# A transformer layer on one core: projection, second norm, router and scatter of three batches placed inside the attention's steps

## Chip, cores, metric

One of the eight cores of a Trainium2 chip runs the kernel. The metric is the device time in microseconds (us) of the core, median of the runs shown. The names of the engines: PE (TensorE, matrix products), DVE (VectorE), ACT (ScalarE), POOL (GpSimd), SP (the queue that issues most transfers).

## What is computed

Cut to what matters. Four batches of 1024 tokens with 128 channels pass a state-space mixer, a normalisation, an attention of 16 heads of 8 channels, and a mixture of four experts in which each token goes to the one expert with the largest logit.

```python
x = layernorm(x + mixer(x))                      # x1, (4, 1024, 128)
h = layernorm(x) ; h = conv3(h) ; q, k, v = split(h @ attn_w) ; rope(q), rope(k)
p = softmax(causal(q @ k.T / sqrt(8)))           # 16 heads of 8
x = x + (p @ v) @ proj_w                         # x2
h = layernorm(x) ; expert = argmax(h @ router_w)
x = x + silu(h @ wv[expert][:, :512]) * (h @ wv[expert][:, 512:]) @ proj[expert]
out = layernorm(x)
```

## The kernel before, in words

Everything is written out by hand: each engine has one program in order, and semaphores (`s_...`) are the only coupling. What stands in front of an instruction on its own engine delays it.

**Stages.** The mixer, first norm, convolution and projections of q, k and v come first, two batches at a time (to about 180 us). Then comes the attention in steps, then a stretch that prepares the experts' input, then the experts: 35 tiles of 128 sorted rows.

**Attention steps.** A head group is four heads of one batch; there are 16, numbered n = 0 to 15. Each group needs three passes: the maxima of its scores (PE computes scores, DVE reduces them: `max_pair`, `reduce_unit`, 40 units, `MAXU`), the exponentials (PE computes transposed scores again with the maximum folded in, ACT exponentiates: `exp_unit`, 20 units, `EXPU`), and the weighting of the values (`weigh`). Step n holds the maxima of group n, the first 12 exponential units of group n-1 (`HEAD`) and the last 8 of group n-2 (`TAILU`), and the weighting one turn behind. A step is ten turns (`TURNS`): in a turn PE does two maxima units, two exponential units, two more maxima units, at some turns a transpose (of the maxima at turn 1, of the output halves at turns 2 and 7), and the weighting of two units. Steps 16 and 17 have no maxima left; step 17 has only the last 8 exponential units.

**PSUM.** Banks 5 to 7 are a ring for score units of the maxima and for the transposed maxima and output halves (`PLACES`, `ring_bank`). Banks 0 and 1, and 2 and 3, are two pairs that exponential units take in turn; PE may write a pair again when ACT has read it. Bank 4 sums the weighted values.

**The output halves.** `copy_out` (ACT) copies a half from bank 4, `turn_out` (PE) transposes it, and DVE's `normalise` (L1307 to L1314) takes the reciprocal of 16 denominators and multiplies, twice a step, into `o_all`.

**The stretch behind.** The places `AT_O`, `AT_P`, `AT_Z`, `AT_L`, `AT_R` put five units of each batch beside steps 16 and 17 and behind them: `turn_o` transposes the batch's attention output, `project` multiplies with `proj_w`, `turn_normal` transposes the normalised rows, `logits` multiplies with the router, `count_before` sums ranks over partitions. Between them DVE adds x1 (`add_and_normalise`), takes moments with bn_stats, merges their halves, takes an inverse root in 13 small chained steps (`inverse_root`), normalises; `pick_experts` and `choose_rows` are chains of small steps as well. POOL adds x1 and x2 (L1582), then issues eight indirect DMAs a batch (L1588) that scatter the rows sorted by expert. SP loads the experts' tiles (L602) when all scatters have landed.

POOL's only work in the attention is `values`, a copy of a group's values into a padded tile.

The lines that set the order on PE in a step:

```python
for k in (2 * i, 2 * i + 1):
    if k < TAILU and tail:
        exp_unit(lo, lo_g, HEAD + k)
    if k >= TAILU:
        exp_unit(hi, hi_g, k - TAILU)
if maxima:
    max_pair(n, mb, g, 2 * i + 1)
if at is not None:
    beside(at + 2 * i)
    beside(at + 2 * i + 1)
```

## Time and profile before

| what | value |
|---|---|
| median of 3 runs | 896.98 us (896.33 to 901.05) |
| profiled execution, its own time | 896.37 us |
| its span, first to last instruction | 894.4 us |
| PE busy, share of the span | 756.0 us, 85% |
| DVE | 643.4 us, 72% |
| ACT | 408.3 us, 46% |
| POOL | 131.0 us, 15% |
[...]
| chain that ended last, by engine | PE 66%, DVE 18%, issue 6%, ACT 3%, POOL 2% |

Busy time of PE is from modelled ends of matmuls, and includes time in which a started group of products waits. [...] Shares of the span are averages over stages that differ, so the stages have to be read apart.

### The profile page before, as it was taken

What the parts mean: (1) busy time and instruction counts of PE and PEld (TensorE: products, weight loads), DVE (VectorE), ACT (ScalarE), POOL (GpSimd) and SP (SyncE); (2) the same over time, 40 slices, a digit from 0 to 9 for tenths busy, and PEclk for the clock granted to TensorE, in tenths of its full rate; (3) what the DMA queues carried; (4) which work ended last, traced back from release to release, by engine and by line L of the source; (5) the groups of instructions that cost most, each with busy time, mean ns of one, the idle gap of its engine ahead of it and who ended that gap; (6) DMA issues with size and microseconds to landing.
All of it is one profiled execution on the core that took longest, in us unless ns stands there. A gap on an engine that the chain in (4) does not pass through costs nothing.

```text
span 894.4 us, 16444 instructions
## 1 busy us (share of the span) xinstructions
PE 756.0 (85%) x6104; PEld 445.3 (50%) x6104; DVE 643.4 (72%) x1512; ACT 408.3 (46%) x541; POOL 131.0 (15%) x128
## 2 busy tenths in 40 slices
PE   2666976688999999999999999999977651899992
PEld 1642752345555555554555555555544451466661
DVE  4667478587888888888888888888635654266675
ACT  2111112502666666666666666666634220455550
POOL 4103402310000000000000000000104416013333
PEclk9787997855999999999999999999968755899997
DMA  4012401542066311221123212300001103312200
GB/s 140 1 48 60 128 0 51 173 106 49 2 121 107 61 26 33 51 51 36 20 49 51 45 27 33 51 3 3 3 1 48 48 12 130 96 31 73 63 22 23
DMA packets 21897, 46.39 MB, mean 52 GB/s; under 512 B 5545, under 2 KB 14684, under 8 KB 19776
## 3 DMA queue, kind: packets, MB, share of 16 engines
q1 hardware_dynamic: 18912, 38.04, 19.0%
q0 software_dynamic: 2656, 6.31, 2.1%
q10 hardware_dynamic: 256, 1.05, 0.4%
q8 instruction: 48, 0.79, 0.4%
q14 instruction: 25, 0.20, 0.1%
HBM read 28.72 MB, written 15.95 MB: 50 GB/s over the span
## 4 chain that ended last, share of the span: by engine, by line
PE 66%; DVE 18%; issue 6%; ACT 3%; POOL 2%; ACTq 1%; DMA 1%; SPq 1%; POOLq 0%; DVEq 0%
PE ps L741 14%; PE ps L793 13%; PE ps L953 7%; DVE mx L1296 6%; PE ps L766 6%; PE ps L614 6%; PE ps L751 5%; PE ps L972 3%; PE ps L773 3%; PE ps L688 3%; DVE mxb L1296 3%; POOL h_sorted L1588 1%; PE ps L858 1%; PE ps L843 1%; DVE hc L1254 1%
## 5 line engine op out<-in xcount | busy, mean ns | idle before, releaser
L1084 ACT ACTIVATE pT<-ps 128x1024 f32<-128x1024 f32 (+1 forms) x320 | 283.4, 939 | 174.7 <-PE ps L773 126.3
L1296 DVE TENSOR_REDUCE mx<-ps 128x1 f32<-128x512 f32 (+2 forms) x448 | 265.8, 647 | 53.0 <-PE ps L751 32.8
L741 PE MATMUL ps<-ks,qs 64*128 64x512 f32 (+3 forms) x768 | 208.9, 443 | 13.3 <-DVE mx L1296 4.6
L741 PEld LDWEIGHTS ps<-ks,qs 64*128 64x128 f32 x768 | 101.1, 195 | 153.0 <-DVE mx L1296 96.2
L793 PE MATMUL ps<-pT,vs 128*32 128x512 f32 (+3 forms) x1536 | 160.7, 507 | 0.1
L766 PE MATMUL ps<-qs,ks 64*128 64x512 f32 (+3 forms) x768 | 127.7, 390 | 1.2 <-ACT pT L1084 1.2
L1296 DVE TENSOR_REDUCE mxb<-ps 128x2 f32<-128x256 f32 (+2 forms) x192 | 106.8, 598 | 17.9 <-PE ps L751 11.7
L751 PE MATMUL ps<-mask_q,half_b 64*128 64x128 bf16 (+1 forms) x768 | 87.4, 250 | 0.0
L766 PEld LDWEIGHTS ps<-qs,ks 64*128 64x128 f32 x768 | 69.9, 191 | 16.8 <-issue 9.1
L1569 POOL COPY vs<-v_all 128x288 f32<-128x288 f32 x16 | 7.3, 459 | 430.9 <-PE ps L793 430.8
L953 PE MATMUL ps<-w_exp,hT_t 128*128 x140 | 67.6, 606 | 1.5 <-ACT hT_t L1117 1.5
L773 PE MATMUL ps<-mask_k,half_b 64*128 64x128 bf16 (+1 forms) x768 | 65.7, 244 | 0.0
L793 PEld LDWEIGHTS ps<-pT,vs 128*32 128x32 f32 x1536 | 33.7, 109 | 37.6 <-issue 21.5
L688 PE MATMUL ps<-hc,w_qk 128*128 128x512 f32 x32 | 26.1, 963 | 27.2 <-DVE hc L1254 19.1
L1596 POOL DMA_INDIRECT out_dram<-sum_row,h_row x35 | 34.6, 987 | 96.9 <-DVE sum_row L1490 90.8
L1449 DVE TENSOR_TENSOR act_v<-ps,gate 128x512 f32<-128x512 f32 x35 | 24.2, 690 | 33.2 <-PE ps L953 32.9
L751 PEld LDWEIGHTS ps<-mask_q,half_b 64*128 64x128 bf16 x768 | 34.2, 99 | 16.7 <-issue 9.6
L1588 POOL DMA_INDIRECT h_sorted<-zz,dest x32 | 31.0, 969 | 70.7 <-DVE dest L1402 61.9
L1124 ACT ACTIVATE gate<-ps 128x512 f32<-128x512 f32 x35 | 20.9, 597 | 41.3 <-PE ps L953 41.3
L972 PE MATMUL ps<-w_exp,act_T 128*128 x280 | 37.2, 276 | 1.1 <-DVE sum_row L1456 1.0
L972 PEld LDWEIGHTS ps<-w_exp,act_T 128*128 128x128 f32 x280 | 34.0, 192 | 1.5 <-issue 1.5
L953 PEld LDWEIGHTS ps<-w_exp,hT_t 128*128 128x128 f32 x140 | 24.4, 195 | 19.9 <-issue 19.9
(194 smaller groups left out, 810.7 us busy)
## 6 DMA issues: line engine op xcount, KB each, us to landing
qs<-q_parts SPq DMA_DIRECT2D x60, 128.0 KB
ks<-k_parts SPq DMA_DIRECT2D x120, 64.0 KB
h_row<-h_sorted SPq DMA_DIRECT2D x35, 128.5 KB, 2.1
q_parts<-part SPq DMA_DIRECT2D x8, 512.0 KB
k_parts<-part SPq DMA_DIRECT2D x8, 512.0 KB
xt<-in_L_attn_x_dram SPq DMA_DIRECT2D x4, 512.0 KB, 4.5
w_exp<-in_L_ffn_expert_wv_dram SPq DMA_DIRECT2D x4, 512.0 KB, 8.7
w_exp<-n_L_ffn_expert_proj_dram SPq DMA_DIRECT2D x4, 256.0 KB, 9.6
```

What stands on the lines that cost most here:

```text
L614: return nc.tensor.transpose(out_, in_, ident[0:k, 0:k])
L688: last = mm(ps[:, 4 * u + at + h, :], w[:, k * D:(k + 1) * D], hc[u][:, 512 * h:512 * h + 512], start=True, stop=True)
L741: last = mm(ps[:, ring_bank(n, 2 * k + r), a * nk:(a + 1) * nk], qs[g][rows(h, KZ), h // 2, t * P:(t + 1) * P], ks[g][rows(h, KZ), h // 2, ...
L751: last = mm(o, half_b[rows(r, 64), c, :], mask_q[rows(r, 64), c, :].unsqueeze(1).broadcast_to([64, m, P]), start=False, stop=(c == 1), ski ...
L766: last = mm(ps[:, pair + bank, col:col + nq], ks[g][rows(h, KZ), h // 2, j * P:(j + 1) * P], qs[g][rows(h, KZ), h // 2, q0:q0 + nq], start ...
L773: last = mm(o, half_b[rows(r, 64), c, :], mask_k[rows(r, 64), c, :].unsqueeze(1).broadcast_to([64, m, P]), start=False, stop=(c == 1), ski ...
L793: last = mm(ps[VW * h:VW * h + VW, OBANK, q0 - 512 * half:512], vs[par][:, j, h, :], pT[u % 4][:, at:at + nq], start=(j == 0), stop=(j == ...
L953: mm(ps[:, 2 * s2 + v, :], hT_t[s2][:, :], w_exp[:, e, v * DFF:(v + 1) * DFF], start=True, stop=True).then_inc(s_gv, 1)
L972: last = mm(ps[:, YBANK, 0:D], act_T[k % 2][:, f, :], w_exp[:, e, at:at + D], start=(f == 0), stop=(f == FT - 1))
L1084: A(pT[k % 4][:, 0:w].rearrange("p (r q) -> p r q", r=2), ps[:, pair:pair + 2, 0:w // 2], ACT.Exp, scale=SCALE).then_inc(s_ex, 1)
L1296: V.tensor_reduce(to[:, heads[0] % 2, at:at + m, col], ps[:, ring_bank(n, idx), 0:m * nk].rearrange("p (h k) -> p h k", h=m), AX_X, ALU.ma ...
L1588: G_.indirect_dma_start(out=h_sorted, out_offset=bass.IndirectOffsetOnAxis(ap=dest[:, b, r:r + 1], axis=0), in_=zz[b % 2][:, r, :], in_off ...
```

## The change

Three parts.

1. **Units in the steps.** The five PE units of batches 0 to 2 are placed behind the weighting of given turns (`BESIDE`): for batch b, `turn_o` and `project` in step 4b+6 at turns 1 and 4; `turn_normal`, `logits` and `count_before` in step 4b+8 at turns 0, 2 and 8. Each takes a PSUM pair out of the same alternation as the exponential units (`PAIRED`, `PAIR`, `take_pair`). ACT copies each result out (`x2`, `lgc`, `rkc` are SBUF copies of projection, logits and rank sums). DVE's part is cut into pieces behind the four reductions of a turn (`beside(n, i)`): moments, merging, root, row numbers, choice of the expert, offsets, rows. Batch 3 stays behind the steps.
2. **Division once a batch.** ACT copies each transposed half with its denominators back into `v_all` (`keep_half`), twice a step. Once a batch DVE inverts all 128 x 128 denominators (`invert_batch`) and POOL multiplies (`normalise_batch`). For batch 3 DVE divides 12 heads, then 4 (`normalise_last`).
3. **POOL.** It adds x1 to the projection and x1 to x2, normalises the rows with eight tensor_scalar instructions (`normal`), and scatters batches 0 and 1 inside the steps (of n = 9 and 13), batch 2 behind them. `zz`, `x2`, `turned_c` and the small tiles are now single and lie beside the attention's tiles.

```diff
-        AT_O = (0, 5, 15, 30)
...
-        BANK_O, BANK_P, BANK_L, BANK_R = (6, 6, 6, 0), (6, 6, 6, 2), (6, 6, 6, 4), (7, 7, 7, 5)
+        BESIDE = {}
+        for b in range(NB - 1):
+            first = 4 * b + 6
+            BESIDE[first, 1] = TURN_O, b
+            BESIDE[first, 4] = PROJECT, b
+            BESIDE[first + 2, 0] = TURN_N, b
+            BESIDE[first + 2, 2] = LOGITS, b
+            BESIDE[first + 2, 8] = RANKS, b
...
+        PAIRED += [(what, NB - 1) for what in (TURN_O, PROJECT, TURN_N, LOGITS, RANKS)]
+        PAIR = {u: 2 * (i % 2) for i, u in enumerate(PAIRED)}
+        BEFORE = {u: PAIRED[i - 2] for i, u in enumerate(PAIRED) if i > 1}
```

PE:

```diff
+            def take_pair(unit):
...
+                if what == "exp":
+                    pe.wait_ge(s_ex, NEU * b + BEFORE[unit][2] + 1 + EX_CREDIT)
+                elif what == TURN_O:
+                    pe.wait_ge(s_oca, b + 1)
+                elif what == PROJECT:
+                    pe.wait_ge(s_opc if b < NB - 1 else s_x2, b + 1)
+                elif what == TURN_N:
+                    pe.wait_ge(s_h2, b + 1)
...
             def exp_unit(n, g, idx):
...
-                pe.wait_ge(s_ex, NEU * n + idx - 1 + EX_CREDIT)
+                take_pair(("exp", n, idx))
...
             def step(n, mb, g, maxima=True, tail=True, head=True):
...
-                    if at is not None:
-                        beside(at + 2 * i)
-                        beside(at + 2 * i + 1)
...
+                    if (n, i) in BESIDE:
+                        beside(*BESIDE[n, i])
```

ACT:

```diff
+            def keep_half(n, half, bank):
+
+                act.wait_ge(s_ot, 2 * n + half + 1 + OT_CREDIT)
+                g = n % HG
+                A(v_all[:, n // HG, 4 * half:4 * half + 4, 4 * g:4 * g + 4, :],
+                  ps[:, bank, :].rearrange("p (t h d) -> p t h d", t=4, h=4)[:, :, :, 0:VC], ACT.Copy).then_inc(s_on, 1)
...
+                elif what == PROJECT:
+                    act.wait_ge(s_pj, b + 1)
+                    if b > 0:
+                        act.wait_ge(s_zz, b)
+                        act.wait_ge(s_acc, b)
+                    A(x2[:, :, :].rearrange("p r d -> p (r d)"), banks(at, 2), ACT.Copy).then_inc(s_opc, 1)
...
+                    if k % 2 == 1 and (n, k // 2) in BESIDE:
+                        beside(*BESIDE[n, k // 2])
```

DVE:

```diff
-                    if idx == AFTER_0 and tail:
-                        normalise(n - 2, b, (g + 2) % 4, 0, ring_bank(n, OUT_0))
-                    if idx == AFTER_1 and tail:
-                        normalise(n - 2, b, (g + 2) % 4, 1, ring_bank(n, OUT_1))
...
+            def invert_batch(b):
+                dve.wait_ge(s_on, 2 * HG * (b + 1))
+                if b > 1:
+                    dve.wait_ge(s_ob, b - 1)
+                invert(b, slice(0, NH), s_inv)
...
+            def beside(n, i):
+
+                for b in range(NB - 1):
+                    d, at = n - (4 * b + 6), (n - (4 * b + 6), i)
+                    if at == (0, 8):
+                        dve.wait_ge(s_x2, b + 1)
+                    if at in ((0, 8), (0, 9)):
+                        moments(2 * i - 16, 2 * i - 14)
+                    if at in ((1, 0), (1, 1)):
+                        moments(2 * i + 4, 2 * i + 6)
+                    if at == (1, 2):
+                        merge()
+                    if d == 1 and 3 <= i <= 5:
+                        root(5 * i - 15, min(5 * i - 10, ROOT_STEPS), b)
+                    if at == (1, 6):
+                        number_rows(b)
+                    if at == (2, 4):
+                        dve.wait_ge(s_lgc, b + 1)
+                        first_choice(lgc[:, :, :])
+                    if at == (2, 5):
+                        next_choice(1)
+                        next_choice(2)
+                    if at == (2, 6):
+                        next_choice(3)
+                        count_rows()
+                    if at == (3, 0):
+                        dve.wait_ge(s_rkc, b + 1)
+                        offsets(rkc[:, 0, :], rkc[:, 1, :])
+                    if at == (3, 1):
+                        choose_rows(b)
...
             for n in range(4 * NB):
...
+                step(n, n % HG, tail=(n > 1))
+                if n % HG == 1 and n > HG:
+                    invert_batch(n // HG - 1)
```

POOL:

```diff
+            def normal(b):
+                pool.wait_ge(s_rt, b + 1)
+                if b > 0:
+                    pool.wait_ge(s_scat, 16 * CH * b)
+                for r in range(CH):
+                    last = G_.tensor_scalar(zz[:, r, 0:D], x2[:, r, :], mvc[:, r, 0:1], scc[:, 1, r:r + 1],
+                                            ALU.subtract, ALU.mult)
+                last.then_inc(s_zz, 1)
...
+                if n % HG == 2 and b >= 0:
+                    normalise_batch(b)
...
                 values(n, n // HG, n % HG)
+                if n % HG == 2 and b >= 0:
+                    add_residual(b)
+                if n % HG == 3 and b >= 0:
+                    normal(b)
+                if n % HG == 1 and b >= 1:
+                    scatter(b - 1)
```

How this moves instructions, at three places. First PE, step 6 around the end of turn 4, before and then with the change. L766 and L806 are score products of an exponential unit, L741 and L763 those of a maxima unit, L793 and L833 the weighting, L773 and L813 masks:

```order
L766 MATMUL ps<-qs_104,ks_105 128x512 x2
L773 MATMUL ps<-mask_k,half_b 128x128 x4
L741 MATMUL ps<-ks_107,qs_106 128x512 x2
L793 MATMUL ps<-pT_114,vs_110 32x256 x4
L793 MATMUL ps<-pT_115,vs_110 32x128 x4
L741 MATMUL ps<-ks_107,qs_106 128x512 x2
L766 MATMUL ps<-qs_104,ks_105 128x384 x2
```

```order
L806 MATMUL ps<-qs_104,ks_105 128x512 x2
L813 MATMUL ps<-mask_k,half_b 128x128 x4
L763 MATMUL ps<-ks_107,qs_106 128x512 x2
L833 MATMUL ps<-pT_114,vs_110 32x256 x4
L833 MATMUL ps<-pT_115,vs_110 32x128 x4
L880 MATMUL ps<-w_proj,turned_c 128x128 x8
L763 MATMUL ps<-ks_107,qs_106 128x512 x2
L806 MATMUL ps<-qs_104,ks_105 128x384 x2
```

The projection (L880) now stands between the weighting of turn 4 and the first maxima pair of turn 5; nothing else changed place.

Second DVE, step 7, turns 2 to 6, before and then with the change (L1296 and L1362 are the reductions of the maxima):

```order
L1296 TENSOR_REDUCE mx_119<-ps 128x1 x8
L1310 RECIPROCAL rden_125<-ps 128x16
L1313 TENSOR_TENSOR o_all<-ps,rden_125 128x4x32
L1296 TENSOR_REDUCE mx_119<-ps 128x1 x4
L1296 TENSOR_REDUCE mxb_121<-ps 128x2 x2
L1296 TENSOR_REDUCE mx_119<-ps 128x1 x4
L1296 TENSOR_REDUCE mxb_121<-ps 128x2 x2
L1296 TENSOR_REDUCE mx_119<-ps 128x1 x4
```

```order
L1362 TENSOR_REDUCE mx_119<-ps 128x1 x4
L1408 TENSOR_SCALAR hvc<-mvc 128x8
L1410 TENSOR_SCALAR scc<-hvc 128x8
L1412 TENSOR_SCALAR hvc<-hvc 128x8
L1414 TENSOR_SCALAR scc<-scc 128x8
L1416 TENSOR_TENSOR hvc<-scc 128x8
L1362 TENSOR_REDUCE mxb_121<-ps 128x2 x2
L1362 TENSOR_REDUCE mx_119<-ps 128x1 x2
L1418 TENSOR_TENSOR hvc<-hvc 128x8
L1420 SCALAR_TENSOR_TENSOR scc<-hvc,scc 128x8
L1416 TENSOR_TENSOR hvc<-scc 128x8
L1418 TENSOR_TENSOR hvc<-hvc 128x8
```

The reciprocal and product of the output half are gone, and pieces of the inverse root stand between the reductions.

Third POOL, from the staging copy of group 6 on, before and then with the change:

```order
L1569 COPY vs_110<-v_all 128x32x9
L1569 COPY vs_111<-v_all 128x32x9
L1569 COPY vs_110<-v_all 128x32x9
L1569 COPY vs_111<-v_all 128x32x9
L1569 COPY vs_110<-v_all 128x32x9
```

```order
L1699 TENSOR_TENSOR o_all<-v_all,rden_125 128x1024
L1693 COPY vs_110<-v_all 128x32x9
L1706 TENSOR_TENSOR x_130<-x_130,x 128x1024
L1713 TENSOR_TENSOR zz<-x,x_130 128x8x128
L1693 COPY vs_111<-v_all 128x32x9
L1720 ISA
L1720 TENSOR_SCALAR zz<-x_130,mvc,scc 128x128 x8
L1693 COPY vs_110<-v_all 128x32x9
L1693 COPY vs_111<-v_all 128x32x9
L1729 DMA h_sorted<-zz,dest 17408x257 x8
```

Division, two additions, eight row normalisations and eight indirect DMAs now stand between the staging copies.

## Rows read from the trace of the kernel before

**Rows 1.** Stretches: step 14, the stretch behind step 15; busy us and count of each engine
```profile
core 0: us, PE busy (x) PEld busy (x) DVE busy (x) ACT busy (x) POOL busy (x), PEclk, DMA share, GB/s
579.40:608.20 28.80, 28.53 (x303) 14.92 (x299) 24.72 (x48) 18.81 (x23) 0.46 (x1) 1.00 0.01 3
636.90:763.40 126.50, 77.11 (x514) 54.46 (x510) 60.94 (x260) 36.81 (x43) 40.45 (x36) 0.70 0.13 45
```

**Rows 2.** Groups by line, DVE, 579.4 to 608.2 (step 14)
```profile
line engine op names shapes xcount | busy us, mean ns | idle before us <-releasers
L1296 DVE TENSOR_REDUCE mx<-ps 128x1 f32<-128x512 f32 (+3 forms) x28 | 16.6, 647 | 3.0 <-PE ps L751 1.7 <-PE ps L741 1.2
L1296 DVE TENSOR_REDUCE mxb<-ps 128x1 f32<-128x512 f32 (+3 forms) x13 | 7.4, 604 | 0.9 <-PE ps L751 0.5
...
L1310 DVE RECIPROCAL rden<-ps 128x16 f32<-128x16 f32 x2 | 0.5, 248 | 0.0
```

**Rows 3.** Groups by line, ACT, the same step
```profile
L1084 ACT ACTIVATE pT<-ps 128x1024 f32<-128x1024 f32 (+2 forms) x20 | 17.7, 939 | 9.6 <-PE ps L773 6.7 <-PE ps L766 2.8
L1061 ACT ACTIVATE oT<-ps 128x512 f32<-128x512 f32 x2 | 1.2, 600 | 0.4 <-PE ps L793 0.4
```

**Rows 4.** Timeline, turn 8 of step 13: start, length, engine, line, tiles, count
```profile
573.77 0.50 PE L741 MATMUL ps<-ks,qs 64*128 64x512 f32 x2
574.59 0.96 PE L741 MATMUL ps<-ks,qs 64*128 64x512 f32 x2
...
574.31 2.48 DVE L1296 TENSOR_REDUCE mx<-ps 128x1 f32<-128x512 f32 x4 [0.34 <-PE ps L741]
```

**Rows 5.** Timeline, PE, units of the stretch behind, at full clock
```profile
637.57 1.09 PE L614 MATMUL ps<-cst,o_all 128*128 128x128 f32 x8
...
640.56 4.09 PE L843 MATMUL ps<-w_proj,turned_c 128*128 128x128 f32 x16
...
691.28 1.95 PE L858 MATMUL ps<-w_router,turned_c 128*128 128x4 f32 x16
```

**Rows 6.** Timeline, DVE: merging, choice, first and last step of an inverse root
```profile
677.85 0.17 DVE L1154 TENSOR_TENSOR hvc<-stc 128x8 f32<-128x8 f32 x1
...
693.27 0.19 DVE L1378 TENSOR_REDUCE lmax<-ps 128x8 f32<-128x32 f32 x1 [6.46 <-PE ps L858]
...
695.09 0.40 DVE L1389 TENSOR_TENSOR_SCAN incl<-pick,zero 128x8 f32<-128x8 f32 x4
...
728.30 0.17 DVE L1334 TENSOR_SCALAR hvc<-mvc 128x8 f32<-128x8 f32 x1
...
730.58 0.17 DVE L1341 SCALAR_TENSOR_TENSOR scc<-hvc,scc 128x8 f32<-128x8 f32 x1
```

**Rows 7.** Timeline, DVE, turns 4 to 6 of step 13
```profile
563.51 0.76 DVE L1296 TENSOR_REDUCE mxb<-ps 128x2 f32<-128x256 f32 x2 [0.18 <-PE ps L751]
564.58 2.50 DVE L1296 TENSOR_REDUCE mx<-ps 128x1 f32<-128x512 f32 x4 [0.31 <-PE ps L741]
567.21 1.29 DVE L1296 TENSOR_REDUCE mxb<-ps 128x2 f32<-128x512 f32 x2
568.73 0.69 DVE L1296 TENSOR_REDUCE mx<-ps 128x1 f32<-128x512 f32 x1 [0.23 <-PE ps L741]
```

**Rows 8.** Source line of a reciprocal of eight elements: ns min/median/max
```profile
L1246 DVE RECIPROCAL sc<-sc x4: 190/194/196, 56.0 to 139.9; 128x8 f32<-128x8 f32 x4
```

**Rows 9.** Timeline, DVE and POOL at 679 us
```profile
678.78 3.07 DVE L1334 TENSOR_SCALAR hvc<-mvc 128x8 f32<-128x8 f32 x1
...
679.42 2.38 POOL L1582 TENSOR_TENSOR zz<-x,x 128x1024 f32<-128x1024 f32 x1
```

**Rows 10.** Stretches with and behind the logits of batch 1
```profile
691.30:694.50 3.20, 3.20 (x29) 2.19 (x28) 1.06 (x6) 1.61 (x2) 0.00 (x0) 1.00 0.00 0
694.60:696.00 1.40, 1.40 (x15) 0.90 (x11) 0.82 (x7) 1.17 (x2) 0.00 (x0) 0.54 0.00 0
```

**Rows 11.** Timeline, batch 3: output turned, ranks ready, first scatter
```profile
716.61 1.91 PE L614 MATMUL ps<-cst,o_all 128*128 128x128 f32 x8
...
744.07 0.17 DVE L1402 CAST dest<-rank 128x8 uint32<-128x8 f32 x1
...
747.40 0.98 POOL L1588 DMA_INDIRECT h_sorted<-zz,dest  x1 [0.28 <-POOL zz L1582]
```

More of the change, by code:

```diff
@@ L925, in _ @@
             turn_out(4 * NB - 1, 1)
-            for at in range(LAST, AT_END):
-                beside(at)
+            for what in (TURN_O, PROJECT, TURN_N, LOGITS, RANKS):
+                beside(what, NB - 1)
             pe.wait_ge(s_experts, 16 * 2 * NE)
@@ L1316, in step @@
-            def step(n, g, b, tail=True):
-                for idx in range(NMU):
-                    if idx == 0 and tail:
-                        dve.wait_ge(s_mt, n - 1)
-                    reduce_unit(n, g % 2, idx)
-                    if idx == AFTER_0 and tail:
-                        normalise(n - 2, b, (g + 2) % 4, 0, ring_bank(n, OUT_0))
-                    if idx == AFTER_1 and tail:
-                        normalise(n - 2, b, (g + 2) % 4, 1, ring_bank(n, OUT_1))
-                combine(n, g % 2)
@@ new lines, in step @@
+            def step(n, g, tail=True):
+                for idx in range(NMU):
+                    if idx == 0 and tail:
+                        dve.wait_ge(s_mt, n - 1)
+                    reduce_unit(n, g % 2, idx)
+                    if idx % 4 == 3:
+                        beside(n, idx // 4)
+                combine(n, g % 2)
+            V.memset(zero8[:, :], 0.0)
+            V.memset(count[:, :], 0.0)
+            for n in range(4 * NB):
+                step(n, n % HG, tail=(n > 1))
+                if n % HG == 1 and n > HG:
+                    invert_batch(n // HG - 1)
@@ new lines, in _ @@
+            for i in range(TURNS):
+                beside(4 * NB, i)
+            normalise_last(0)
+            for i in range(2):
+                beside(4 * NB + 1, i)
+            dve.wait_ge(s_es, NEU * (4 * NB - 2))
+            chain.link(V.memset(zrow[:, :, :], 0.0))
+            V.tensor_copy(zrow[:, :, 2 * D:DR].bitcast(U32), con(C_IDZ, 2 * NE).unsqueeze(2)
+                          ).then_inc(s_zrow, 1)
+            b = NB - 1
+            normalise_last(1)
+            dve.wait_ge(s_pj, b + 1)
@@ new lines, in _ @@
+            dve.wait_ge(s_acc, b)
+            V.tensor_tensor(x2[:, :, :], x1[:, b, :, :],
+                            banks(PAIR[PROJECT, b], 2).rearrange("p (r d) -> p r d", d=D), ALU.add).then_inc(s_x2, 1)
+            dve.wait_ge(s_x2, b + 1)
+            moments(0, CH)
+            merge()
+            root(0, ROOT_STEPS, b)
+            number_rows(b)
+            dve.wait_ge(s_rt, b + 1)
+            for r in range(CH):
+                last = V.tensor_scalar(zz[:, r, 0:D], x2[:, r, :], mvc[:, r, 0:1], scc[:, 1, r:r + 1],
+                                       ALU.subtract, ALU.mult)
@@ L1422, in _ @@
+            last.then_inc(s_zz, 1)
+            dve.wait_ge(s_lg, b + 1)
+            first_choice(ps[:, PAIR[LOGITS, b], 0:CH * NE].rearrange("p (r e) -> p r e", e=NE))
+            for e in range(1, NE):
+                next_choice(e)
+            count_rows()
+            dve.wait_ge(s_rp, b + 1)
+            offsets(ps[:, PAIR[RANKS, b], 0:NE], ps[:, PAIR[RANKS, b], NE:2 * NE])
+            choose_rows(b)
             V.tensor_tensor(above[:, :, :], count[:, :].unsqueeze(2).broadcast_to([P, NE, NB * KT]),
```

362 lines of the change are left out of this document (195 added, 167 removed).

## Prediction

> **What bounds the kernel now.** I read the stages first. One attention step takes 28.8 us, its PE is busy for 28.5 of them at the full clock, and the stretch from the last step with maxima to the first expert product takes 126.5 us with PE busy for only 77 and a mean clock of 0.70 [rows 1]. So PE bounds the steps 2 to 15, and a serial chain bounds the 126.5 us. The change carries work from the second kind of place into the first, and everything hangs on what that work costs where PE is full.
>
> Next I read who has room in a step. DVE's two groups of maximum reductions take 24.0 us and sit idle for 3.9, always for PE [rows 2]. ACT is busy for 17.7 + 1.2 us and a small copy [rows 3]: it has 9 us of room. But DVE's idle time is not free. PE writes score units into a ring of three banks, four to a turn (a tenth of a step). In a turn of 512-wide units without masks the first pair takes 0.50 us and the second 0.96, because its last unit needs the bank that the reduction begun at 574.31 frees [rows 4]. PE already waits some 0.45 us there: any delay of DVE that its own gap does not absorb goes straight to PE.
>
> **Added to PE in the steps.** Batches 0 and 1 put all five units into steps with maxima, batch 2 its first two; its other three fall into step 16, which has none. At full clock turning the attention output takes 1.09 us, the projection 4.09, the logits 1.95 [rows 5]. Turning the normalised rows is the same shape as the first, 1.09. The four small rank products I put at 0.75, between the pace of the other weight loads and the 1 us or so that the slow clock gives them. Sum 9.0 us for a whole batch, 5.2 for two units: 2 x 9.0 + 5.2 = **23.2 us**. Nothing covers it.
>
> **Handover of the score pairs.** Each unit takes one of the two PSUM pairs that the exponentials use. The second exponential unit after it needs ACT's copy, 1.02 us or more for 1024 columns, against some 0.7 us of PE work in between (a pair of maxima, one exponential unit): 0.45 us of PE's time for each of eight large units, **3.6 us** (bounds 0, if the freed DVE time pays it, and 8, if each copy waits behind another activation). The small copies of logits and ranks cost nothing, nor do the 32 new copies of the half outputs: ACT has the room.
>
> **Added to DVE.** Two normalisations a step go, 2 x (0.25 + 0.29). They ended before DVE waited for PE anyway, so removing them gives no time, only room in turns 3 and 8. Added for a batch [rows 6]: moments 1.65 us in four pieces, merging 0.8 (677.85, up to the row numbers ahead of 678.78), the root 728.30 to 730.75, 2.45 in three pieces, the choice of an expert 693.27 to 695.49, 2.2 in three, offsets and ranks 1.3 in two, seven steps of some 0.17 and their waits. Against the gaps of their turns:
> - Root, behind the reductions of turns 3, 4 and 5: the gaps in DVE's rows from 560.85 to 568.73 are 0.18 + 0.31 + 0.13 + 0.23 = 0.85 us [rows 7]. Loss 2.45 - 0.85 = 1.6.
> - Choice, behind turns 4, 5 and 6: gaps about 0.4. Loss 1.8.
> - Moments: 0.1 behind turn 8, and 0.5 behind turn 9, where the combination of the maxima follows without a gap. Those of the next step and the merging find the large gaps of turns 1 to 3. Offsets 0.3, row numbers 0.1.
> - Inverting all denominators of a batch, 128 elements, straight behind the combination. Eight elements take 0.19 us and sixteen 0.25 [rows 2, 8]: 0.0065 us an element, about 1.0 in all. [...] All of it delays the next step.
>
> [...]
>
> So 4.4 us for each of two batches (0.6 + 1.6 + 0.1 + 1.8 + 0.3), 2.3 for batch 2, and 3 x 1.0 of inversions: **14.1 us**. Bounds: 1 us, if PE only needs DVE's total to fit (about 5 us of the units in the fullest step, against 3.9 idle plus 1.1 freed), and 27, if nothing of the gaps counts. I take the sum by turns, because the 0.96 row shows a ring without reserve.
>
> **GpSimd and the clock.** GpSimd gets the division, two additions and eight row normalisations a batch. A DVE step on eight elements that met GpSimd's 2.38 us addition took 3.07 us [rows 9] in place of 0.17 [rows 6]. The division and the additions lie beside PSUM reductions, which no row shows held up. The eight normalisations begin as the root ends, a turn ahead of the row numbers, and the staging copy of values falls near a root or choice unit: I take 1.5 us in all. Between 691.3 and 694.5, with the logits in it, the granted clock was 1.00, and right after, 0.54 [rows 10]: 2 us for two batches. Together **3.5** (bounds 0 and 20).
> All other new waits have cover: the output is turned after two turns, 5.8 us into a step, while combination (1.2), inversion (1.0) and a division priced as the 2.38 us addition end at 4.6; x2 is ready two turns before its moments; the scatters of batches 0 and 1, some 10 us each, end before the rows are written again.
> Sum in the steps: 23.2 + 3.6 + 14.1 + 3.5 = **44.4 us added**.
>
> **Taken from the stretch behind.** Step 16 is now bound by ACT: 20 exponentials 17.7, copies 1.5, the two new half copies some 0.6, and a quarter us of latency a turn, 22.3. Its three PE units of batch 2 each hold ACT up, 4.1 in all. Step 17 has 8 exponentials, five full and three narrower ones, some 6.9 us, 1.1 of latency and copy, and then last weights, copy, turn, half copy, division: 3.8 more; 11.8. From turning batch 3's output (716.61) to the first expert product (763.45) it took 46.8. Of that, 2.4 go because GpSimd's sum of batch 3 no longer queues behind batch 2's scatter (ranks end at 744.24, first scatter 747.40 [rows 11]), 0.5 because no logits of batch 2 stand ahead of the projection, 0.6 by the clock of the first unit, and 0.8 come back, since that sum now meets the merging on DVE: 44.1. Together 22.3 + 4.1 + 11.8 + 44.1 = 82.3 against 126.5: **44.2 us saved**. The experts (131.0) stay.
>
> Net +0.2 on the profiled execution's 896.37, itself 0.6 below the median of 896.98: **897 us**. A measurement of this kernel can tell about 0.5%, 4.5 us, from no change.
>
> **Rivals.**
> 1. *DVE's units vanish in its idle time* (faster, 0.29). For it: 3.9 us idle and 1.1 freed a step hold all that a step gets. Against it: the 0.96 row. DVE then costs 4 instead of 14.1, clock and port 2 instead of 3.5: 896.6 - 10.1 - 1.5 = 885.
> 2. *GpSimd blocks DVE in the full steps* (slower, 0.12). Price 2.9 us a hit [rows 9], places: the row numbers of steps 7, 11 and 15 against the eight normalisations, root and choice units against the staging copies, eight in all. From four full hits it decides: + 4 x 2.9 - 1.5 gives 907. [...]
> 3. *The clock falls behind the logits* (slower, 0.08). If two or three turns of steps 8 and 12 run at half clock, near 4.9 in place of 2.9 us, that is 5 us each and 906. For it: the 0.54 row. Against: there PE had also waited before, which it does not in the steps.
> 4. *The tail shrinks less* (slower, 0.07): ACT and PE wait for each other at each unit of steps 16 and 17, 6 us more, 903.
>
> **Chances.** Forecast 0.40 (its own range 892 to 901); rival 1 0.29, and 0.04 for a faster mix of small errors: faster 0.33, same 0.40, slower 0.27. The range reaches past rival 1 to 883 and to the upper rivals, 908; about 2 in 10 lie outside.
>
> **What would show it.** Steps 6, 10 and 14 longer by 7 to 8 us (the inversion ahead of them among it), 8 and 12 by 6 to 7, 7, 11 and 15 by about 2, the others still 28.8; the first expert product at about the same time as now, with the stretch behind step 15 near 82 us; PE's clock near 1.00 up to step 16. Wrong if steps 7, 11 and 15 stay at 28.8 (rival 1), if DVE's root, row-number or choice steps show 1 to 3 us (rival 2), or if the clock of a stretch in steps 8 or 12 reads below 0.9 (rival 3).

## The result, and the profile after

The changed kernel takes **889.5 us** (median of 15 runs, 887.3 to 893.76) against 896.77 (894.47 to 903.05, 15 runs): ratio 0.9911, 95% interval 0.989 to 0.9933. That is 0.9% faster. I had forecast 897, no change. The head of its profile and its chain:

```profile
span 886.0 us, 16478 instructions
PE 751.7 (85%) x6104; PEld 439.5 (50%) x6104; DVE 613.5 (69%) x1428; ACT 420.6 (47%) x582; POOL 163.0 (18%) x158
...
PE 66%; DVE 20%; issue 6%; ACT 3%; POOL 2%; DMA 1%; SPq 1%; POOLq 0%; DVEq 0%; ACTq 0%
```

The shares hardly moved. The stages did. Each attention step writes its maxima out at turn 1, so SP's rows for this (the *marks*) show where the steps lie. Timeline of the changed kernel, SP (start, duration; the first row is step 2, the row of 614.15 merges those of the steps 14 to 16, and the last row is the same view of a shorter window; rows of some marks are left out):

```profile
237.80 1.28 SPq L571 DMA_DIRECT2D qs<-m_neg  x2
266.55 1.29 SPq L571 DMA_DIRECT2D qs<-m_neg  x2
...
324.03 1.29 SPq L571 DMA_DIRECT2D qs<-m_neg  x2
353.58 1.29 SPq L571 DMA_DIRECT2D qs<-m_neg  x2
388.18 1.29 SPq L571 DMA_DIRECT2D qs<-m_neg  x2
419.99 1.29 SPq L571 DMA_DIRECT2D qs<-m_neg  x2
454.78 1.28 SPq L571 DMA_DIRECT2D qs<-m_neg  x2
484.61 1.29 SPq L571 DMA_DIRECT2D qs<-m_neg  x2
519.21 1.29 SPq L571 DMA_DIRECT2D qs<-m_neg  x2
551.03 1.29 SPq L571 DMA_DIRECT2D qs<-m_neg  x2
584.29 1.29 SPq L571 DMA_DIRECT2D qs<-m_neg  x2
614.15 66.30 SPq L571 DMA_DIRECT2D qs<-m_neg  x6
...
648.75 1.26 SPq L571 DMA_DIRECT2D qs<-m_neg  x2
```

The interval between two marks is a step from turn 1 to turn 1, 28.74 us where nothing was added, the same as before. The others, by the mark with which they begin (the forecast column adds up the prediction's terms for the same stretch):

| interval from | holds | measured above 28.74 | forecast |
|---|---|---|---|
| 324.03, 454.78, 584.29 | inversion; behind 454.78 and 584.29 also offsets | 0.81; 1.09, 1.12 | 1.0; 1.3 |
| 353.58, 484.61, 614.15 (34.60) | attention output turned, projection, their handovers, moments | 5.86 | 6.7 |
| 388.18, 519.21 (31.81) | root, row numbers, normalised rows turned, handover | 3.07 | 3.24 |
| 419.99, 551.03 (34.79, 33.26) | logits, choice, ranks | 6.05, 4.52 | 4.5, and 1 of clock |

The first score unit of step 16 starts at 673.17, against 636.90 before [rows 1]: 36.3 us later, though the first mark stands 2.95 us earlier, at 237.80 against this row of the kernel before:

```profile
240.75 1.28 SPq L548 DMA_DIRECT2D qs<-m_neg  x2
```

So **39.2 us were added in the steps**, not 44.4.

The same windows as in [rows 1], for the changed kernel: a plain step, the steps 6, 7 and 8, and the stretch behind step 15 (columns as there; PEclk is the clock granted to PE as a share of its full speed):

```profile
267.23:295.29 28.06, 27.81 (x292) 14.46 (x287) 23.56 (x43) 19.29 (x25) 0.46 (x1) 1.00 0.56 98
353.58:388.18 34.60, 33.28 (x323) 19.24 (x322) 25.24 (x51) 21.38 (x27) 5.19 (x3) 1.00 0.20 34
388.18:419.99 31.81, 30.25 (x309) 15.81 (x305) 26.50 (x64) 20.59 (x26) 6.71 (x9) 1.00 0.22 36
419.99:454.78 34.79, 33.27 (x321) 17.99 (x317) 26.20 (x62) 19.78 (x27) 0.46 (x1) 0.95 0.20 34
673.17:754.92 81.75, 46.41 (x386) 27.45 (x383) 23.10 (x103) 32.33 (x44) 17.87 (x17) 0.75 0.13 43
```

PE stays nearly full in the steps, and the stretch behind them shrank from 126.5 to 81.75, 44.8 less. Two rows of PE's timeline mark its end part, batch 3's output turned and the first expert product; in [rows 11] the first stood at 716.61:

```profile
710.52 1.97 PE L636 MATMUL ps<-cst,o_all 128*128 128x128 f32 x8 [1.23 <-DVE o_all L1389]
...
754.92 3.52 PE L992 MATMUL ps<-w_exp,hT_t 128*128 x4 [0.64 <-ACT hT_t L1183]
```

The sum for the profiled pair: -2.95 ahead of the steps, +39.2 in them, -44.8 behind, experts 131.1 against 131.0; -8.4, as the spans show (894.4 to 886.0). The medians are 7.3 apart. The steps and the stretch behind them explain 5.6 of it (44.8 less 39.2); what comes ahead of the steps differs from one execution to the next, as the first experiment shows, and the remaining 1.7 is not accounted for.

### The profile page after: what moved, and what is told of

Its sections match the earlier page's. It is cut to its first block, busy times and chain, and to the rows that moved or that the text cites. A ratio compares the mean times of both kernels' runs of the same rounds, so it can differ in the third digit from the quotient of the medians.

```text
span 886.0 us, 16478 instructions
## 1 busy us (share of the span) xinstructions
PE 751.7 (85%) x6104; PEld 439.5 (50%) x6104; DVE 613.5 (69%) x1428; ACT 420.6 (47%) x582; POOL 163.0 (18%) x158
## 4 chain that ended last, share of the span: by engine, by line
PE 66%; DVE 20%; issue 6%; ACT 3%; POOL 2%; DMA 1%; SPq 1%; POOLq 0%; DVEq 0%; ACTq 0%
PE ps L763 13%; PE ps L833 13%; DVE mx L1362 8%; PE ps L992 7%; PE ps L636 6%; PE ps L806 6%; PE ps L773 5%; PE ps L710 4%; DVE mxb L1362 3%; PE ps L1011 3%; PE ps L813 3%; PE ps L880 2%; DVE hc L1320 2%; PE ps L669 1%; PE ps L896 1%
## 5 line engine op out<-in xcount | busy, mean ns | idle before, releaser
L1362 DVE TENSOR_REDUCE mx<-ps 128x1 f32<-128x512 f32 (+2 forms) x448 | 266.3, 647 | 80.0 <-PE ps L763 44.6
L763 PE MATMUL ps<-ks,qs 64*128 64x512 f32 (+3 forms) x768 | 211.2, 443 | 20.8 <-DVE mx L1362 12.6
L763 PEld LDWEIGHTS ps<-ks,qs 64*128 64x128 f32 x768 | 100.9, 195 | 156.8 <-DVE mx L1362 98.1
L833 PE MATMUL ps<-pT,vs 128*32 128x512 f32 (+3 forms) x1536 | 158.5, 500 | 0.2 <-ACT oT L1100 0.2
L806 PE MATMUL ps<-qs,ks 64*128 64x512 f32 (+3 forms) x768 | 127.5, 388 | 4.3 <-ACT turned_c L1125 1.5
L1362 DVE TENSOR_REDUCE mxb<-ps 128x2 f32<-128x256 f32 (+2 forms) x192 | 106.7, 598 | 19.8 <-PE ps L773 14.1
L773 PE MATMUL ps<-mask_q,half_b 64*128 64x128 bf16 (+1 forms) x768 | 86.9, 250 | 0.0
L806 PEld LDWEIGHTS ps<-qs,ks 64*128 64x128 f32 x768 | 69.4, 190 | 17.6 <-ACT pT L1144 9.0
L813 PE MATMUL ps<-mask_k,half_b 64*128 64x128 bf16 (+1 forms) x768 | 64.5, 242 | 0.0
L833 PEld LDWEIGHTS ps<-pT,vs 128*32 128x32 f32 x1536 | 33.5, 108 | 38.0 <-issue 21.7
L710 PE MATMUL ps<-hc,w_qk 128*128 128x512 f32 x32 | 24.2, 899 | 27.2 <-DVE hc L1320 19.1
L773 PEld LDWEIGHTS ps<-mask_q,half_b 64*128 64x128 bf16 x768 | 33.8, 99 | 16.6 <-issue 9.2
```

The lines of the kernel that those rows point to most:

```text
L710: last = mm(ps[:, 4 * u + at + h, :], w[:, k * D:(k + 1) * D], hc[u][:, 512 * h:512 * h + 512], start=True, stop=True)
L763: last = mm(ps[:, ring_bank(n, 2 * k + r), a * nk:(a + 1) * nk], qs[g][rows(h, KZ), h // 2, t * P:(t + 1) * P], ks[g][rows(h, KZ), h // 2, ...
L773: last = mm(o, half_b[rows(r, 64), c, :], mask_q[rows(r, 64), c, :].unsqueeze(1).broadcast_to([64, m, P]), start=False, stop=(c == 1), ski ...
L806: last = mm(ps[:, pair + bank, col:col + nq], ks[g][rows(h, KZ), h // 2, j * P:(j + 1) * P], qs[g][rows(h, KZ), h // 2, q0:q0 + nq], start ...
L813: last = mm(o, half_b[rows(r, 64), c, :], mask_k[rows(r, 64), c, :].unsqueeze(1).broadcast_to([64, m, P]), start=False, stop=(c == 1), ski ...
L833: last = mm(ps[VW * h:VW * h + VW, OBANK, q0 - 512 * half:512], vs[par][:, j, h, :], pT[u % 4][:, at:at + nq], start=(j == 0), stop=(j == ...
```

## Experiments

A time that stands without a number of runs is that of a single execution. In what follows "steps" are read off SP's marks, from one mark to the next, which is free of what happened before the attention.

**The two kernels again, unchanged.**

> The kernel before, unchanged, for its stretches ahead of the steps. In the two profiles so far the write-out of group 1's maxima starts at 240.75 us before and at 237.80 with the change, 2.95 us earlier, though the change touches nothing there. Theory A (chance of one execution: the granted clock of the first 60 us was 0.88 against 1.00): this profile can lie anywhere from 237 to 242. Theory B (something in the change shortens it): it is again within 0.5 us of 240.75.

> The kernel with the change, unchanged, for its parts that differ between executions. Ahead of the steps (write-out of group 1's maxima at 237.80 us before, clock of the first 30 us at 1.00; kernels without the change gave 240.75, 238.37, 238.63, 239.52, 239.90 and a clock of 0.80 to 0.82). Theory A (chance): it lies in 238 to 241 here. Theory B (the change shortens the setup): 238 or below and a clock of 1.00 again. The drop of the clock behind batch 0's logits (0.70 between 428 and 432 us) cost about 1.5 us there and nothing for batch 1; by chance it can come for either, both or none.

Before: 895.75 us, first mark 238.37, steps 28.73. After: 888.59 us, first mark 238.52, steps 29.55, 34.60, 31.79, 34.78, 29.85, 34.58, 31.80, 33.23, 29.85: the table above within 0.03. So the additions in the steps repeat; what precedes the attention does not. In the profiled executions of this study the first mark stood between 237.0 and 238.5 where PE's granted clock in the first 30 us was 1.00, and between 238.4 and 241.0 where it was 0.80 to 0.82. One row of the windows from the changed kernel, one from the kernel before:

```profile
0.00:30.00 30.00, 6.12 (x26) 5.19 (x27) 17.36 (x45) 7.17 (x23) 14.95 (x25) 1.00 0.33 105
```

```profile
0.00:30.00 30.00, 6.08 (x26) 5.16 (x27) 17.35 (x45) 7.14 (x23) 15.01 (x25) 0.81 0.33 105
```

The instructions there are the same and the busy times nearly so, hence I do not count the 2.95 us of the profiled pair as work of the change. What sets the level is open, and so is whether the change has a part in it: four of nine profiled kernels with it showed 1.00, none of five without it. The experts vary in the same way: they took 131.0 us in the first execution of the kernel before and 133.3 in this one (893.7 less the first expert product at 760.37).

**The division alone.** Part 2 of the change made on the kernel before, units left behind the steps.

```diff
-            def normalise(n, b, eg, half, bank=5):
...
+            def invert_batch(b):
...
+                V.reciprocal(rden[b % 2][:, :, :], v_all[:, b, :, :, HD]).then_inc(s_inv, 1)
```

> The kernel before with only the second part of the change: ACT copies the halves back, DVE inverts once a batch, GpSimd multiplies; all units stay behind step 15. Theory 1 (PE waits through the three-bank ring, the removed normalisations only leave room that nothing uses): steps stay 28.74 us, three of them 0.8 longer, so 899 us, ratio 1.00 to 1.005. Theory 2 (the removed 1.1 us of DVE a step give PE time): steps get shorter by 0.2 to 0.5 us, 890 to 894 us.

898.87 us (12 runs), ratio 1.0014, interval 0.9988 to 1.004. Steps 28.73, and three of 29.54: each inversion costs 0.81, and taking two normalisations out of every step gives nothing: the steps without an inversion keep their 28.73, as the forecast had it. Timeline of the changed kernel, DVE, the first inversion:

```profile
347.50 0.95 DVE L1374 RECIPROCAL rden<-v_all 128x128 f32<-128x128 f32 x1
```

It takes 0.95 us for 128 elements. The straight line through 8 and 16 elements [rows 2, 8] gave 1.0.

**The division as before, in the changed kernel.** `keep_half`, `invert_batch` and `normalise_batch` go, `normalise` comes back into turns 2 and 7.

> The changed kernel with part 2 of the change undone: DVE divides each half of an output from PSUM, twice a step, as before the change; no half copies on ACT, no inversion once a batch, no product on GpSimd. Theory 1 (by turns): the three inversions of 0.81 us go, 2.4 us less; the divisions come back into turns 2 and 7, where the merging and, for some pieces, the normalisations' freed room was used, at most 0.5 us a batch: 887 to 889, with three steps less that are longer by 0.8. Theory 2 (DVE's total counts): 16 us of DVE's work come back and 3 us go, spread over all steps; no step has room for 1.1 us more beside the pieces, so the steps with pieces grow by up to 1 us each: 891 to 895.

888.46 us (6 runs), ratio 0.992, 0.9888 to 0.9951. The inversion's 0.81 goes (28.73, later 29.03 for 29.86), step 6 keeps its 34.61, steps 7 and 11 take 32.14 and 32.13 instead of 31.81. In time from the first mark to the first expert product it is 0.9 us faster than the changed kernel. DVE is busy for 623.8 us in it, 10.3 more than in the changed kernel, and on balance no time is lost by that. Part 2 of the change gives nothing; the gain is that of parts 1 and 3 together, which were not separated.

**Small pieces on DVE, by turn.** Five chained products of eight elements, used by nothing, behind the reductions of given turns, in the kernel before:

```diff
+                    if idx in (15, 19, 23) and tail:
+                        for _ in range(5):
+                            chain.link(V.tensor_tensor(junk[:, :], junk[:, :], junk[:, :], ALU.mult))
```

> The kernel before with five more chained DVE steps on eight elements (1.0 us) behind the reductions of each of turns 3, 4 and 5 of steps 2 to 15; they compute nothing that is used. Theory 1 (each piece costs its length less the gap of its turn): 3.0 - 0.85 = 2.1 us a step, 30 us in all, step 30.9 us. Theory 2 (PE only needs DVE's total to fit; DVE is idle for 3.9 us a step): below 0.5 us a step.

> The same fifteen steps, but behind the reductions of turns 1, 2 and 8, where the gaps are 0.82, 0.32 (behind the normalisation) and 0.34. Theory 1: 3.0 - 1.5 = 1.5 us a step, 21 us in all. Theory 2: as in the run before, below 0.5. If the loss is well below theory 1 in both runs, a piece has more cover than its own gap, which is what the forecast's step sizes suggest (39.2 us measured against 44.4).

Marks of the steps 5 and 6 with the pieces in turns 3, 4 and 5, then of the steps 6 and 7 with the pieces in turns 1, 2 and 8:

```profile
332.06 1.29 SPq L549 DMA_DIRECT2D qs<-m_neg  x2
362.91 1.29 SPq L549 DMA_DIRECT2D qs<-m_neg  x2
```

```profile
359.80 1.29 SPq L549 DMA_DIRECT2D qs<-m_neg  x2
389.78 1.29 SPq L549 DMA_DIRECT2D qs<-m_neg  x2
```

Turns 3, 4 and 5: 929.99 us, steps 30.85, 2.11 longer. Turns 1, 2 and 8: 913.25 us, steps 29.98, 1.24 longer. The same instructions cost 1.7 times as much in one place as in the other. The first number is the 2.1 expected from the rule that a piece costs its length less the gap of its turn; the second is 0.26 below the 1.5 expected, so the rule ranks the places and overrates the cost somewhat where the gaps are large. Theory 2 allowed 0.5 in either place: the 3.9 us for which DVE is idle in a step do not cover the pieces. In the first kernel the 14 steps make 30 of the 34 us that it is slower than the kernel before; most of the rest comes behind step 15 and was not followed.

**The root cut.** Eight of the 13 root steps of batches 0 to 2 left out; this kernel leaves out the three Newton iterations, so its rows are not normalised by the same root.

```diff
+                    if b < NB - 1 and 3 < i < ROOT_STEPS - 1:
+                        continue
```

> The change without the three Newton iterations of the inverse root for batches 0 to 2: 8 of 13 chained DVE steps go (one of turn 3's five, all of turn 4's, two of turn 5's three); the rows are scaled by the first guess. Theory 1 (a piece costs its length less the gap of its turn, 2.1 us a step in the run with pieces in turns 3 to 5): the stretch from step 7 to step 8 falls from 3.07 above 28.74 to about 1.5. Theory 2 (what is lost there is the handover of PSUM pairs): it stays at 3.0.

886.9 us. Step 7 takes 30.79 and step 11 30.77 in place of 31.81: +2.05 over a plain step. The removed eight steps are worth 1.02, so DVE's pieces do cost PE time and theory 2, by which nothing changes, is out. But the 1.5 expected from theory 1 is missed by half a microsecond. Added up again, what remains is 1.0 for turning the rows, 0.4 of handover and some 0.6 for row numbers and the five root steps left: four of them take 0.8 us in turn 3, whose gap is 0.18 [rows 7], and the gap of turn 4, empty now, does not help them. That sum, 2.0, was made after the result, so it does not test the rule.

**The pieces spread by the gaps.** The same instructions in the same order on DVE, cut after the gaps of their turns:

```diff
-                    if d == 1 and 3 <= i <= 5:
-                        root(5 * i - 15, min(5 * i - 10, ROOT_STEPS), b)
+                    if d == 1 and 3 <= i <= 7:
+                        cuts = (0, 3, 5, 6, 7, ROOT_STEPS)
+                        root(cuts[i - 3], cuts[i - 2], b)
...
-                    if at == (1, 6):
+                    if at == (1, 0):
...
-                    if at == (3, 0):
+                    if at == (3, 1):
```

> The changed kernel with DVE's pieces spread after the gaps of their turns: moments three at turn 7 and one at turn 8 of the projection's step, then four at turn 1; row numbers at turn 0; merging at turn 2; the root in five pieces of 1 to 6 steps at turns 3 to 7 instead of three at turns 3 to 5; the choice in six pieces at turns 3 to 8 instead of three; offsets and rows at turns 1 and 2 of the next step. The same instructions in the same order. Theory 1 (a piece costs its length less the gap of its turn): root 1.6 to about 0.8 a batch, choice 1.8 to about 0.4, moments 0.6 to 0.1, offsets 0.3 to 0: 6 to 8 us less than the changed kernel, near 882; the step with the root at +2.0 to +2.4 in place of +3.07, the step with the choice at +3.2 in place of +4.5. Theory 2 (only DVE's total of a step counts): within 1 us of the changed kernel, near 889. By the way: the step with the projection then shows the handover of its two units by itself, +5.06 of PE's work and what remains.

Timeline of this kernel, SP, the marks of the steps 6 to 10:

```profile
355.33 1.29 SPq L571 DMA_DIRECT2D qs<-m_neg  x2
389.59 1.29 SPq L571 DMA_DIRECT2D qs<-m_neg  x2
420.64 1.29 SPq L571 DMA_DIRECT2D qs<-m_neg  x2
454.01 1.28 SPq L571 DMA_DIRECT2D qs<-m_neg  x2
483.61 1.29 SPq L571 DMA_DIRECT2D qs<-m_neg  x2
```

Step 6 takes 34.26 (-0.34), the root's 31.05 (-0.76), the choice's 33.37 and, for batch 1, 32.00 (-1.26 for 33.26), the one behind 29.60 (-0.26). The root's +2.31 and batch 1's +3.26 are as expected. From the first mark to DVE's last reductions of maxima it is 6.6 us shorter than the changed kernel (426.45 against 433.07). Theory 2, by which only DVE's total counts, would have left the steps alone; it falls. The median is 885.4 us (6 runs), ratio 0.9871, 0.9834 to 0.9907, only 4 us below the changed kernel and 3 short of the expected 882: in the profiled execution the first mark is 1.8 late, and the experts take 133.2 in place of 131.1, in the first 20 us of which PE's clock was 0.80 in place of 0.92. As the kernel before showed both times for its experts, 131.0 and 133.3, this need not be an effect of the spreading; what sets it is open.

**GpSimd's work doubled.** The division, the sum of x1 and x2 and the eight normalisations issued twice.

> The changed kernel in which GpSimd issues the division, the sum of x1 and x2 and the eight row normalisations of batches 0 to 2 twice each, the same values again: 2.0, 2.4 and 6.2 us more a batch, 10.6 in all, beside DVE in three steps of four. GpSimd has the time for it, and PE takes the results later than they then are. Theory 1 (the port costs nothing here): every step within 0.1 us of the changed kernel's, 888 to 891. Rival 2 of the prediction (GpSimd blocks small DVE steps): the second eight normalisations, 408 to 415, lie beside the row numbers and the reductions of turns 5 to 8 of the root's step; a held step is 2.9 us, so the root's step grows by 3 us or more, 9 us in all, 898.

888.13 us (5 runs), ratio 0.9903, 0.9869 to 0.9937. Steps 29.56, 34.60, 31.97, 34.68, 29.85. Only the root's step grew, by 0.16. Its timeline, GpSimd, then DVE in the same turns:

```profile
398.87 0.50 POOL L1693 COPY vs<-v_all 128x288 f32<-128x288 f32 x1 [22.11 <-PE ps L833]
403.29 12.54 POOL L1730 TENSOR_SCALAR zz<-x,mvc,scc 128x128 f32<-128x128 f32 x16 [3.92 <-DVE scc L1420]
```

```profile
399.07 0.29 DVE L1420 SCALAR_TENSOR_TENSOR scc<-hvc,scc 128x8 f32<-128x8 f32 x1
...
405.49 0.17 DVE L1429 CAST zz<-small 128x8 uint32<-128x8 f32 x1
405.65 2.19 DVE L1362 TENSOR_REDUCE mxb<-ps 128x1 f32<-128x384 f32 x4
...
414.40 0.33 DVE L1369 TENSOR_SCALAR mxs<-mx 128x32 uint32<-128x32 uint32 x1
```

A root step beside GpSimd's copy takes 0.29 in place of 0.17, a combination step beside the second normalisations 0.33 in place of 0.18, the row numbers 0.17 as ever, and the reductions out of PSUM their usual time (2.48 us for four of 512 columns, as in [rows 4]). Sixteen normalisations do not hold DVE as one addition of 128x1024 did [rows 9].

The hold itself repeats, but only with additions. In the kernel before, three of the four additions began while DVE was in a chain of small steps, and each time one step took 3.02 to 3.13 us, up to the end of the addition. A second one besides that of [rows 9], POOL and then DVE:

```profile
708.49 2.35 POOL L1582 TENSOR_TENSOR zz<-x,x 128x1024 f32<-128x1024 f32 x1
```

```profile
707.86 3.02 DVE L1339 TENSOR_TENSOR hvc<-scc 128x8 f32<-128x8 f32 x1
```

The fourth addition began beside the statistics of the moments, which kept their length, and one small step behind them took 0.77. In the changed kernel the addition of batch 3, behind the steps, does the same: it runs from 719.05 to 721.40, and the small DVE step begun at 720.68 takes 0.75. In the steps, the additions (also when issued twice) met only reductions out of PSUM, which kept their length (2.19 us for four of 384 columns, at 374.56, beside a doubled addition, as at 571.29 in the kernel before). So rival 2 fails there because of where the additions stand, and because the normalisations hardly hold DVE; an addition beside the root or the choice was not tried in a full step.

**The projection's weights side by side.** PE's projection reads its stationary operand `turned_c` at a stride of eight elements. Two ways to lay it out densely: ACT writes at a stride, or ACT reads PSUM at a stride and writes densely. The second:

```diff
-                    last = mm(ps[...], oc[:, :, r], w_proj[:, :],
+                    last = mm(ps[...], turned_c[:, r * P:(r + 1) * P], w_proj[:, :],
...
-                    A(turned_c[:, :], banks(at, 2), ACT.Copy).then_inc(s_oca, 1)
+                    A(turned_c[:, :].rearrange("c (r p) -> c r p", r=CH),
+                      banks(at, 2).rearrange("c (p r) -> c r p", r=CH), ACT.Copy).then_inc(s_oca, 1)
```

> The change with the transposed attention output stored in the order in which the projection loads it: ACT reads PSUM in order and writes SBUF at a stride, PE loads dense weights. Theory: the projection's 4.02 us are set by its strided weight loads (244 ns each; the logits' dense ones take 117), so it falls to 1.9 to 2.2 us; three of them lie in full steps and count one for one, the fourth is in the chain of batch 3: 6 to 8 us in all, 882 us, if ACT's strided copy stays near 1.03 us. Rival: ACT's copy gets slower by as much as PE gains (over 2 us), and the time stays at 889.

> The same, but ACT reads PSUM at a stride of 8 and writes SBUF in order. The same theory and rival; the run before and this one tell which side of ACT bears the stride. If both copies stay at 1.03 us, both give 882.

Writing at a stride: 886.28 us (6 runs), ratio 0.9879, 0.984 to 0.9918; step 6 shorter by 1.1, as the copy now takes 1.92 us. Reading at a stride: **881.86 us** (6 runs), ratio 0.9819, 0.978 to 0.9859; step 6 takes 32.60 in place of 34.60. (The 244 and 117 ns in the expectation are the spacing of the weight loads; the rows below give their lengths.) Groups by line between 350 and 640 us, the changed kernel (projection, its weight loads, the copy), then the kernel that reads at a stride:

```profile
L880 PE MATMUL ps<-w_proj,turned_c 128*128 128x128 f32 x48 | 12.2, 408 | 0.0
L880 PEld LDWEIGHTS ps<-w_proj,turned_c 128*128 128x128 f32 x48 | 11.7, 334 | 0.6 <-issue 0.6
L1116 ACT ACTIVATE turned_c<-ps 128x1024 f32<-128x1024 f32 x3 | 3.1, 1024 | 2.9 <-PE ps L636 2.9
```

```profile
L879 PE MATMUL ps<-w_proj,turned_c 128*128 128x128 f32 x48 | 6.2, 281 | 0.0
L879 PEld LDWEIGHTS ps<-w_proj,turned_c 128*128 128x128 f32 x48 | 5.6, 191 | 0.6 <-issue 0.6
L1115 ACT ACTIVATE turned_c<-ps 128x1024 f32<-128x1024 f32 x3 | 3.1, 1024 | 2.9 <-PE ps L636 2.9
```

The projection falls from 4.07 to 2.05 us a batch, and the copy that reads PSUM at a stride costs nothing more.

**Both together.**

> The same spreading of DVE's pieces, on the kernel whose ACT copy of the turned output reads PSUM at a stride and writes the projection's weights side by side. Theory 1: the 6 to 8 us of the spreading and the measured 7.6 us of the side-by-side weights add, near 875, since the one is DVE's delay of PE in turns 7 and later and the other PE's own time in turn 4. Theory 2: about 882, as with the side-by-side weights alone.

**877.79 us** (6 runs), ratio 0.9805, interval 0.9769 to 0.984: the fastest of the study, by the ratios 1.1% below the changed kernel. The interval overlaps that of the side-by-side weights alone, so it is the stretches that show the spreading adds to them: from the first mark to the first expert product the changed kernel took 517.1 us, with the pieces spread 510.8, with the weights side by side 507.7, with both 504.7. Step 6 takes 32.25, the root's 31.04, as the two parts alone add up to. It stays 3 above the 875 expected: both steps with logits showed the fall of the clock here (0.73 and 0.63 in the lowest windows of 4 us; 33.32 and 33.37 against 32.00), and the experts again took 133.3.

## Why the prediction was wrong

The step that failed is one sum: **"Sum in the steps: 44.4 us added"**. It measured 39.2, while the saving behind the steps came out as forecast, 44.8 for 44.2, and so "no change" became a gain. The terms that were too large are the handovers and moments (0.8 us measured for 1.5 a batch), GpSimd and the clock (1.5 for 3.5 in all) and the inversions (0.81 for 1.0 each). The mechanism, by which PE bounds the steps and DVE's pieces delay it turn by turn, was right in the main; the inserted pieces cost 2.11 and 1.24 where it gives 2.1 and 1.5. Term by term, measured against forecast:

- *PE's units.* The rows match: turning the output 1.09 for 1.09, projection 4.08 for 4.09, logits 1.95 for 1.95 [rows 5]; the rank products 0.61 for 0.75. As the ends of products overlap, a turning delays the next product by 1.02 and the projection by 4.00; this makes about 1 us less than forecast in all, and it is contained in the figures by step below.
- *Handover of the score pairs*, forecast 0.45 for each of eight, 3.6. PE's waits in the changed kernel between 350 and 640 us (total, times, longest); the same view of the kernel before lists no wait (it counts idle time only, and in [rows 4] PE waits within a product's busy time):

```profile
PE ps L763 <- DVE mx L1362: 5.9, 10, 1.0
PE ps L763 <- DVE mxb L1362: 1.5, 4, 0.6
PE ps L806 <- ACT x L1122: 1.2, 3, 0.4
PE ps L806 <- ACT turned_c L1125: 0.8, 2, 0.4
PE ps L806 <- ACT turned_c L1116: 0.6, 3, 0.2
```

  The last three rows are the handovers (of the projection, of the turned rows, of the turned output): 0.4, 0.4 and 0.2 each, 2.6 us.
- *DVE, 14.1.* Root and row numbers forecast 1.7 a batch, measured 3.07 less turning the rows (1.02) and its handover (0.38), 1.67. Choice, logits and ranks 4.52 for 4.5. Offsets 0.3, measured 0.28 and 0.31. Inversions 3 x 0.81 for 3 x 1.0, 0.6 less. Steps 6, 10 and 14 took 5.86 instead of 6.7, 2.5 us less in all: without turning and projection, 0.8 is left for the two handovers and the moments, which were forecast at 1.5. How the 0.8 divides between them is not shown, for the waits of the handovers (0.6) and what spreading the moments gave (0.34) come to more than that.
- *GpSimd and the clock, 3.5.* GpSimd's 1.5 were next to nothing: the row numbers took 0.18, and one root step 0.29; the doubling moved a step by 0.16 at most. Inside the steps GpSimd's hold of DVE shows in the 0.1 us of that root step, and as several tenths only behind them, in the 0.75 at 720.68 (0.16 for the steps that follow). The clock took 1.5 for batch 0 and nothing for batch 1, forecast 2.0. Windows of the changed kernel with and behind the logits of batch 0 (423.78 to 425.7), then those of batch 1 (from 554.81):

```profile
420.00:424.00 4.00, 4.00 (x42) 2.06 (x39) 2.67 (x5) 1.80 (x3) 0.00 (x0) 1.00 0.03 8
424.00:428.00 4.00, 4.00 (x40) 3.29 (x43) 1.81 (x3) 1.53 (x3) 0.00 (x0) 0.87 0.01 4
428.00:432.00 4.00, 4.00 (x46) 1.93 (x38) 2.03 (x5) 1.41 (x3) 0.00 (x0) 0.70 0.73 131
...
554.00:558.00 4.00, 4.00 (x44) 3.06 (x36) 1.31 (x3) 0.71 (x3) 0.00 (x0) 1.00 0.02 4
558.00:562.00 4.00, 4.00 (x53) 2.19 (x51) 3.52 (x7) 2.96 (x4) 0.19 (x1) 1.00 0.54 100
```

- The errors: 2.5 (steps 6, 10 and 14: handovers and moments, and 0.5 of PE's own time) + 0.6 (inversions) + 2.0 (GpSimd and clock) = 5.1 of the 5.2 us. Handovers, GpSimd's hold and the clock in a full step had no row of their own before the change; they were priced from rows of other stretches, and all came out cheaper.
- *The tail* was right: step 16 24.9 for 26.4, step 17 12.5 for 11.8, the rest 44.4 for 44.1; together 81.75 for 82.3.

Then 3 us that were no part of the sum: the profiled pair differs by them ahead of the steps.

Of the signs that the prediction named, step 6 came out 6.7 us longer, the inversion among it (0.81 + 5.86), below the 7 to 8; a window behind the logits read below 0.9, its sign for rival 3; the two others did not show.

**Rival 1** (DVE's units vanish in its idle time, 885) stands near the measured time and is wrong all the same. It said that the steps with the root stay at 28.8; they took 31.8, and the inserted, the cut and the spread pieces all came out by turns. Only the steps tell the two theories apart, not the end. **Rival 2** (GpSimd blocks DVE) did not occur in the places that it named: row numbers, root and choice kept their lengths but for 0.1 us, also with the work doubled. The "port" in the price of rival 1 and in an expectation is GpSimd's hold of DVE; that the two engines share one is shown by no run, the runs show only these lengths. **Rival 3** (the clock) occurred at a third of its price for a fall, 1.5 us for 5: one fall in most executions profiled, none in one, two in another, with 0.57 to 0.73 as the granted clock of the lowest 4 us of each. **Rival 4** did not occur: steps 16 and 17 took 37.4 us for a forecast of 38.2.

Of the chances: the forecast was the right order of events with a net of +0.2 as the difference of two sums of 44, each uncertain by 5. With such a difference the case "same" deserved less than 0.40, and the mix of small errors, to which I gave 0.04 on the fast side, more. The measured time lies between the forecast's own range and rival 1, and it is this mix that it came from.

## What to carry to other kernels

When an engine is full and work is moved into it, read the cost of a piece on its neighbour from the gap of the very turn it goes into, not from the neighbour's idle total (here the same pieces cost 2.11 us a step in turns 3, 4 and 5 and 1.24 in turns 1, 2 and 8); then place the pieces by those gaps, which here gave 6.6 us in the steps (4 by the medians) for no change of work. Taking out work that already fits into the gap of its turn (here DVE's division: the steps kept their 28.73 us) is worth nothing. The weight operand that PE read at a stride was worth re-laying in the copy out of PSUM that is made anyway, on the side that reads PSUM: the projection fell from 4.07 to 2.05 us and the copy kept its 1.02, where writing at the stride made it 1.92.
